# Last layer: one of four rows of the final normalisation moves from ScalarE to VectorE

### Which function is being tuned?

```python
def sage_conv(x, src, dst, num_nodes, W_l, b_l, W_r):
    agg = jax.ops.segment_sum(x[src], dst, num_segments=num_nodes)
    cnt = jax.ops.segment_sum(jnp.ones((src.shape[0],), x.dtype), dst, num_segments=num_nodes)
    mean = agg / jnp.maximum(cnt, 1.0)[:, None]
    out = mean @ W_l.T + b_l + x @ W_r.T
    norm = jnp.linalg.norm(out, axis=-1, keepdims=True)
    return out / jnp.maximum(norm, EPS)
...
h = jax.nn.relu(sage_conv(x, src, dst, N, W_l0, b_l0, W_r0))
h = jax.nn.relu(sage_conv(h, src, dst, N, W_l1, b_l1, W_r1))
x = _layernorm(x + h, axis=-1)      # (x - mean) / sqrt(var + 1e-5)
```

### What was edited?

VectorE normalises row 0 of each node or late edge group out of the PSUM bank, as the last operation on groups in its part of round n+6, ahead of the edge sums; ScalarE waits for it and then writes rows 1 to 3. The last of these still signals `normed`. VectorE's loop is told to look back nine rounds for repeated patterns, as ScalarE's does.

```diff
-        idx_copied = sem("idx_copied")
+        idx_copied, first_normed = sem("idx_copied"), sem("first_normed")
...
-                        for j in range(J):
+                        at.wait(act, first_normed, lambda i: up(i - 6, *FULL))
+                        for j in range(1, J):
                             ins = nc.scalar.activation(to[:, j, :], bank[2 + n % 6][:, j * F:(j + 1) * F], ACT.Identity,
                                                        bias=nmean[:, at.i % 2, j:j + 1], scale=inv[:, at.i % 2, 4 + j:5 + j])
                         ins.then_inc(normed, 1)
...
                     if S2.kind(n) in FULL:
                         V.bn_stats(bn6[:, n % 2, 1, :], row_pair(v, 1)).then_inc(raw_ready, 1)
+                    n = at.i - 6
+                    if S2.kind(n) in FULL:
+
+                        at.wait(dve, nmean_done, rounds2)
+                        if S2.kind(n) == LATE:
+                            to = results[:, at.value(lambda i: up(i - 6, LATE) - 1)]
+                        else:
+                            last = 12 if S2.kind(n - 3) == EARLY else 9
+                            at.wait(dve, stored[n % 3], lambda i: in_slot(i - last, 3, STORED))
+                            to = x1[:, n % 3]
+                        V.tensor_scalar(to[:, 0, :], bank[2 + n % 6][:, 0:F], inv[:, par, 4:5], nmean[:, par, 0:1],
+                                        ALU.mult, ALU.add).then_inc(first_normed, 1)
                     n = at.i + 1
                     k = S2.kind(n)
                     if k in EDGES:
...
-                run_phase(dve, S2, DEPTH2, body)
+                run_phase(dve, S2, DEPTH2, body, back=9)
```

### What did one profiled run look like?

The page is one execution under the profiler, slowest core; times in us unless marked ns, Lnnn a source line. Parts: engine busy times, 40 slices in busy tenths (PEclk is TensorE's granted clock), DMA queues, the critical chain, the costliest instruction groups (busy, mean ns, idle before and its releaser), DMA issues. The chain is left out here.

```text
span 1355.4 us, 36775 instructions
## 1 busy us (share of the span) xinstructions
PE 1165.2 (86%) x9261; PEld 1049.6 (77%) x9286; DVE 998.3 (74%) x3063; ACT 1074.6 (79%) x4216; POOL 828.4 (61%) x847
## 2 busy tenths in 40 slices
PE   1599999999999999999999949999888788899900
PEld 1499999999999999999999947888755555588700
DVE  3599999999999999877777835878555555599800
ACT  0267777777777878999999977988899999998810
POOL 2467777787777765555555547767257770017775
PEclk9999999999999999999999988999999999999955
DMA  2434444444444433444444338888799998897510
GB/s 75 154 110 146 133 143 147 146 140 143 138 136 147 150 120 122 131 140 139 139 139 137 109 118 250 284 262 276 245 292 299 296 295 260 245 287 245 167 46 30
DMA packets 139093, 236.62 MB, mean 175 GB/s; under 512 B 20011, under 2 KB 34926, under 8 KB 138889
## 3 DMA queue, kind: packets, MB, share of 16 engines
q1 hardware_dynamic: 126216, 210.89, 47.4%
q0 software_dynamic: 12800, 24.85, 7.0%
HBM read 140.44 MB, written 96.54 MB: 175 GB/s over the span
## 5 line engine op out<-in xcount | busy, mean ns | idle before, releaser
L899 POOL TENSOR_TENSOR x<-v,ln_raw 128x512 f32<-128x512 f32 x123 | 128.9, 1048 | 177.4 <-DVE inv L799 172.4
L1094 ACT ACTIVATE junk<-bank 128x128 f32<-128x128 f32 x592 | 194.1, 540 | 0.0
L1106 ACT ACTIVATE x<-bank,nmean,inv 128x128 f32<-128x128 f32 x392 | 187.6, 875 | 0.0
L758 DVE BATCH_NORM_STATS2 ln_raw<-results 128x6 f32<-128x256 f32 x492 | 182.6, 418 | 4.4 <-ACT results L712 4.3
L1060 PE MATMUL bank<-wbuf,x1T 128*128 128x128 f32 x1184 | 183.1, 277 | 0.0
L1060 PEld LDWEIGHTS bank<-wbuf,x1T 128*128 128x128 f32 x1184 | 170.9, 195 | 7.7 <-issue 0.3
L1215 POOL DMA_INDIRECT out_dram<-results,out_idx x100 | 99.9, 999 | 123.2 <-DMA out_dram<-x 93.0
L1094 ACT ACTIVATION_READ_ACCUMULATOR junk<-bank 128x1 f32 x592 | 173.8, 470 | 0.0
L907 POOL TENSOR_TENSOR xb<-xg,bias 128x512 f32<-128x512 f32 x123 | 159.3, 1296 | 6.5 <-PE bank L623 6.5
L1087 ACT COPY x1T<-bank 128x512 f32<-128x512 f32 x148 | 123.4, 834 | 31.4 <-PE bank L1025 30.7
L598 PE MATMUL bank<-wbuf,results 128*128 128x128 f32 x984 | 144.3, 278 | 0.0
(11 more groups left out here) (181 smaller groups left out, 3291.2 us busy)
## 6 DMA issues: line engine op xcount, KB each, us to landing
x_table<-x SPq DMA_DIRECT2D x122, 256.0 KB, 2.0
h_table<-results SPq DMA_DIRECT2D x122, 256.0 KB
rows<-h_table SPq DMA_DIRECT2D x122, 256.0 KB
xg<-x_table SPq DMA_DIRECT2D x122, 256.0 KB, 3.7
xg<-in_x_dram SPq DMA_DIRECT2D x97, 256.0 KB, 2.7
out_dram<-x SPq DMA_DIRECT2D x97, 256.0 KB
inv_count<-inv_line SPq DMA_DIRECT2D x27, 256.0 KB, 4.2
rows<-x_table SPq DMA_DIRECT2D x25, 256.0 KB
```

Of the source, the lines that this page charges most:

```text
L758: ins = V.bn_stats(ln_raw[:, at.i % 2, layer, pair, :], row_pair(of, pair))
L899: Q.tensor_tensor(x1[:, n % 3], v3[:, n % 2], on_rows(ln_part(1 - at.i % 2, 1)[:, 2]), ALU.subtract).then_inc(x1_centred, 1)
L1094: nc.scalar.activation(junk[:, j, :], bank[2 + n % 6][:, j * F:(j + 1) * F], ACT.Square, accum_out=ssq[:, n % 2, j:j + 1]).then_inc(ssq_re ...
L1106: ins = nc.scalar.activation(to[:, j, :], bank[2 + n % 6][:, j * F:(j + 1) * F], ACT.Identity, bias=nmean[:, at.i % 2, j:j + 1], scale=inv ...
```

### How long did it take before?

| | |
|---|---|
| median of three runs | 1354.06 us (1353.63 to 1359.51) |
| the profiled execution, its span | 1357.17 us, 1355.4 us |
| TensorE, matmul busy | 1165.2 us (86%) |
| ScalarE busy | 1074.6 us (79%) |
| VectorE busy | 998.3 us (74%) |
| GpSimd busy | 828.4 us (61%) |

### What happened to the run time?

New time over old: 0.9825, so faster.

The changed kernel takes 1331.68 us (median of 4 runs, 1330.67 to 1334.77) against 1355.55 us for the kernel before beside it: a ratio of 0.9825, 95% interval 0.9802 to 0.9848. That is 23.9 us, or 1.8%, faster. The forecast of 14 us had the direction, but its range of 1332 to 1349 us ended 0.3 us above the measured time.

What follows compares the result with a forecast made beforehand. ScalarE was taken to bound the plain node rounds and the chain of 100 scatters to end the kernel; 15.5 us gained there less 1.5 us in late edge rounds gave 14 us, so 1340 us, range 1332 to 1349.

Steps and rivals of the forecast that it cites:

- transfers as a limit: First 40 plain node rounds: 324 GB/s needed against 316 GB/s highest seen, so 3.0 us a round, about 0.2 us gained.
- The late edge rounds: About six late rounds ahead of the last node store: VectorE's new operation adds 0.25 us each, 1.5 us lost.
- The later rounds: Late edge rounds after about the first six: grow to 4.0 us, under the 5.2 us of four scatters, costing nothing.
- The new wait: ScalarE's wait for VectorE's row in node rounds: met, row done near 1106.9, before the squares end at 1107.14.

### Why was the prediction too small?

**What the gain is.** The plain node rounds were bound by ScalarE's time, and a row of the final normalisation costs it 0.35 us there. Taking one row of four away shortened the 61 plain node rounds that run at a steady pace from 3.201 to 2.866 us, 20.45 us in all. This is the main cause, and a run shows it: with one more operation given to ScalarE behind the three rows, after the signal that frees the PSUM bank, the rounds were 3.242 us and the kernel took 1357.6 us, as long as before (ratio 1.0013). The signal came early in that run too, so it is not what counted. With the change in the node rounds alone the kernel took 1335.4 us, 20.6 us less than before.

**The step that failed: transfers as a limit.** The forecast took 316 GB/s, the highest rate of the stretches it had read, for a limit on the transfers, computed a need of 324 GB/s, and so gave the first 40 plain node rounds, which run beside the message gathers, 3.0 us and a gain of 0.2 us each. They ran at 2.87 us and gained 0.332 us each, at 322 to 323 GB/s. This term was 8 us in the sum and measured 13.3; the 5 us are most of what the forecast missed. The rate needed was computed well; the limit was not one. A stretch of 10 us at a DMA share of 0.97 had shown how fast the kernel had asked, not how fast the engines can go: here the share went from 0.93 to 0.98 while the rounds beside the gathers were as short as those without them, 2.87 and 2.86 us. The Trainium skill's page "Perfetto Trace Analysis", in "Identifying the Most-Contended Engine", says that for DMA the busy share misleads because there are 16 engines; this trace agrees, with a share of 0.98 that held no round up. "HBM Reference" of the Trainium skill, in "Specifications (TRN2)", gives a core that streams alone about 425 GB/s; the 323 GB/s here lie below that, and no run here shows where the limit lies.

**The late edge rounds: right in kind, and over half of it came back.** The forecast gave VectorE's operation 0.25 us and six rounds of it, 1.5 us. It lasts 0.39 us and lengthens a VectorE-bound round by 0.32 us, 1.9 us in six rounds. With four rows left on ScalarE there, those rounds were back at 3.443 us. The forecast did not see that ScalarE's work, the first late group's rows among it, comes earlier in these longer rounds, which returned 1.1 us. Most of that does not hang on the row that ScalarE lost: with an operation added to ScalarE behind its three rows, ScalarE's copy still started 0.24 us after the scaling with which VectorE opens that round, against 1.2 us before the change. The later rounds, at about 3.85 us, stayed under the 5.15 us that four scatters take, as forecast, and cost nothing.

**The new wait: right.** ScalarE's wait for VectorE's row was forecast as met in time. The row ends 0.25 us before the last square does. With VectorE's row moved ahead of its second statistics operation the node rounds went from 2.866 to 2.852 us, so the wait cost at most 0.9 us in all.

**The rest.** In the two profiled executions the scatters took 1.55 us less after the change (127.5 against 129.1 us), a term the forecast didn't have: five scatters of the kernel before were longer than the rest, each ending right behind VectorE's scaling of a round, and none after. Nothing in the change aimed at that; it is luck. 0.9 us was already there ahead of the steady node rounds, 0.7 of it before the first changed instruction, which is luck too. With the 5 us of the transfers and about 1 us from the late rounds these make up the difference between 14 us and the 22.4 us of the two profiled executions. The medians lie 23.9 us apart; that last 1.5 us is in no trace.

### What carries over to other kernels?

- When one engine is busy without a gap through a stretch, an operation taken from it is worth its spacing there (0.35 us here), times the rounds; the record's own duration, 1.07 us on average where records overlap, is not the price. To test it, hand the engine the same time back in work that nobody waits for.
- Don't make a limit out of the highest transfer rate that a kernel has reached while something else held it back. Compare stretches with and without the extra traffic instead.
- Ask of each stretch whether it lies ahead of what ends the kernel: the same operation gained 0.33 us a round in one stage, cost 0.32 us in the next, and nothing in the last.

### What was not expected?

The hundred scatters on GpSimd, 1.287 us apart as a rule, show single gaps 0.1 to 0.45 us longer: five in the kernel before, three with the late rounds left on ScalarE, twelve with VectorE's row moved ahead, and none in the changed kernel or with the extra ScalarE operation. They made the whole chain 127.5 to 129.8 us long. The traces show what they meet. From the kernel before:

```profile
1219.77 1.36 POOL L1215 DMA_INDIRECT out_dram<-results,out_idx  x1 [0.30 <-issue]
...
1220.27 0.69 DVE L1132 SCALAR_TENSOR_TENSOR bank<-bank,inv 128x512 f32<-128x512 f32 x1
```

This scatter takes 1.36 us and not 0.98, and it ends 0.18 us after VectorE's scaling has ended. All twenty long scatters of the three runs end 0.17 to 0.18 us after a scaling has. In the run with twelve they are every third scatter: three scatters take 3.86 us, and the late rounds, with one scaling each, are about 4.0 us long there. So a scatter whose last part falls on that operation seems to be held until it has ended; no run moved either of them to test this.
